# Four of sixteen token chunks transposed by DMA instead of TensorE in an attention block on eight cores

## The edit

Chunks 9, 11, 13 and 15 are no longer transposed by TensorE and copied by VectorE and ScalarE. SyncE waits until ScalarE has written the chunk's buffer and issues one `dma_start_transpose`, 128x2048 bf16 from `xt_s` into the 16 blocks of 128 tokens in `xn_s`, one such transfer in flight at a time. `v_first` of these chunks waits for the transfer, and so does ScalarE before it overwrites the buffer with chunk tc + 2. The counts on the semaphores of the other chunks are adapted.

```diff
--- before.py
+++ after.py
@@ -27,6 +27,7 @@
 NP = 4
 NX = 4
 LAG = 3
+TURNED = (9, 11, 13, 15)
 EARLY = 4
 JE = 3
 JORDER = list(range(JE, ND)) + list(range(JE))
@@ -91,6 +92,11 @@
 def sums_of(n):
 
     return (n // NT) * (NT - 1) + max(n % NT, 1)
+
+
+def turned_before(tc):
+
+    return tc - sum(k < tc for k in TURNED)
 
 
 def build():
@@ -186,6 +192,7 @@
 
         cst_ok, bn_ok, mv_ok, ln1_ok, rs_ok, nr_ok, xt_ok = [sem(n) for n in (
             "cst_ok", "bn_ok", "mv_ok", "ln1_ok", "rs_ok", "nr_ok", "xt_ok")]
+        ld_xt = sem("ld_xt")
         tr_mm, xa_ok, xb_ok, v_mm, v_ev, ar_mm, ar_ev = [sem(n) for n in (
             "tr_mm", "xa_ok", "xb_ok", "v_mm", "v_ev", "ar_mm", "ar_ev")]
         mask_ok, hmt_ok = sem("mask_ok"), sem("hmt_ok")
@@ -209,6 +216,13 @@
             e.dma_start(out=eye_s, in_=eye_d).then_inc(ld_eye, 16)
             e.dma_start(out=bb_s, in_=bb_d).then_inc(ld_bb, 16)
             e.dma_start(out=first_s, in_=first_d).then_inc(ld_first, 16)
+            for i, tc in enumerate(TURNED):
+                e.wait_ge(xt_ok, tc + 1)
+                if i > 0:
+                    e.wait_ge(ld_xt, 16 * i)
+                e.dma_start_transpose(
+                    out=xn_s.rearrange("p (c t) -> p c t", c=ND)[:, :, tc * 128:(tc + 1) * 128],
+                    in_=xt_s[tc % 2]).then_inc(ld_xt, 16)
             for j in range(ND):
                 if j == 0:
                     e.wait_ge(av_mm, NT * 3 * GH)
@@ -300,7 +314,7 @@
                                        rs_s[:, 2 * tc + 1:2 * tc + 2], ALU.mult, ALU.mult).then_inc(nr_ok, 1)
 
             def xn_half(tc):
-                v.wait_ge(tr_mm, 2 * tc + 1)
+                v.wait_ge(tr_mm, 2 * turned_before(tc) + 1)
                 v.tensor_copy(xn_s.rearrange("p (c t) -> p c t", c=ND)[:, 0:8, tc * 128:(tc + 1) * 128],
                               SC[tc % 2][:, 0:NB].bitcast(BF16).rearrange("p (c t) -> p c t", c=8)).then_inc(xa_ok, 1)
 
@@ -323,7 +337,7 @@
             for tc in range(EARLY, NT + LAG):
                 if tc + 3 < NT:
                     stats(tc + 3)
-                if tc + 1 < NT:
+                if tc + 1 < NT and tc + 1 not in TURNED:
                     xn_half(tc + 1)
                 if tc + 3 < NT:
                     shift(tc + 3)
@@ -437,14 +451,16 @@
                              bias=cst_s[:, 1:2], scale=-0.5).then_inc(rs_ok, 1)
 
             def xn_half(tc):
-                s.wait_ge(tr_mm, 2 * tc + 2)
+                s.wait_ge(tr_mm, 2 * turned_before(tc) + 2)
                 s.copy(xn_s.rearrange("p (c t) -> p c t", c=ND)[:, 8:16, tc * 128:(tc + 1) * 128],
                        SC[tc % 2][:, NB:2 * NB].bitcast(BF16).rearrange("p (c t) -> p c t", c=8)).then_inc(xb_ok, 1)
 
             def center(tc):
                 s.wait_ge(nr_ok, tc + 1)
-                if tc >= 2:
-                    s.wait_ge(tr_mm, 2 * (tc - 1))
+                if tc - 2 in TURNED:
+                    s.wait_ge(ld_xt, 16 * (TURNED.index(tc - 2) + 1))
+                elif tc >= 2:
+                    s.wait_ge(tr_mm, 2 * turned_before(tc - 1))
                 s.activation(xt_s[tc % 2], xst[tc % NX], AF.Identity, bias=nr_s[:, tc:tc + 1],
                              scale=rs_s[:, 2 * tc + 1:2 * tc + 2]).then_inc(xt_ok, 1)
 
@@ -505,8 +521,8 @@
             def transposes(tc):
                 t.wait_ge(xt_ok, tc + 1)
                 if tc >= 2:
-                    t.wait_ge(xa_ok, tc - 1)
-                    t.wait_ge(xb_ok, tc - 1)
+                    t.wait_ge(xa_ok, turned_before(tc - 1))
+                    t.wait_ge(xb_ok, turned_before(tc - 1))
                 for half in range(2):
                     dst = SC[tc % 2][:, half * NB:(half + 1) * NB].bitcast(BF16)
                     for c in range(8):
@@ -525,10 +541,12 @@
                     if own >= 2:
                         t.wait_ge(ar_ev, own - 1)
                 for c in range(ND):
-                    if c == 0:
-                        t.wait_ge(xa_ok, tc + 1)
-                    if c == 8:
-                        t.wait_ge(xb_ok, tc + 1)
+                    if tc in TURNED and c == 0:
+                        t.wait_ge(ld_xt, 16 * (TURNED.index(tc) + 1))
+                    if tc not in TURNED and c == 0:
+                        t.wait_ge(xa_ok, turned_before(tc) + 1)
+                    if tc not in TURNED and c == 8:
+                        t.wait_ge(xb_ok, turned_before(tc) + 1)
                     if tc == 0 and c % 4 == 0:
                         t.wait_ge(ld_wv[c // 4], 16)
                     m = t.matmul(fbank(tc), lhsT=xn(c)[:, tc * 128:(tc + 1) * 128],
```

## The program it belongs to

```python
xn = (x - mean(x)) / sqrt(var(x) + 1e-5)              # x: [4, 2048, 2048] float32
q, k, v = heads(xn @ Wq.T), heads(xn @ Wk.T), heads(xn @ Wv.T)   # 16 heads of 128
attn = softmax(q @ k.T * 128 ** -0.5) @ v
base_out = xn @ W_base.T + b_base
onehot = one_hot(argmax(xn @ router_W.T), 8)
h = einsum('bsd,erd->bser', xn, A) * onehot[..., None]
delta = einsum('bser,eor->bso', h, Bw)
return x + attn @ Wo.T + base_out + delta * 2.0
```

## Where the time went without the edit

| | |
|---|---|
| time, median of 3 runs | 1082.18 us (1081.11 to 1298.92) |
| profiled execution, its own time | 1081.1 us |
| its span on the slowest core | 1079.5 us (all cores: 1077.2 to 1079.5) |
| granted TensorE clock, mean of a core | 0.993 to 0.995 |
| TensorE matmul busy | 1041.4 us, 96% of the span |
| VectorE busy | 363.3 us, 34% |
| ScalarE busy | 387.9 us, 36% |
| chain of waits that ended last | 95% TensorE, 2% DMA, 1% ScalarE, 1% VectorE |

### One profiled run, no edit

The page is one execution under the profiler, slowest core; times in us unless marked ns, Lnnn a source line. Parts: engine busy times, 40 slices in busy tenths (PEclk is TensorE's granted clock), DMA queues, the critical chain, the costliest instruction groups (busy, mean ns, idle before and its releaser), DMA issues.

```text
span 1079.5 us, 14097 instructions; the slowest of 8 cores (1077.2 to 1079.5 us)
## 1 busy us (share of the span) xinstructions
PE 1041.4 (96%) x5064; PEld 482.1 (45%) x5064; DVE 363.3 (34%) x577; ACT 387.9 (36%) x370; POOL 52.2 (5%) x102
## 2 busy tenths in 40 slices
PE   2799999999999999999999999999999999999998
PEld 1366444444444444444444444444444444444443
DVE  2575143333333433333343333334443510111011
ACT  2677044334334543333363344335556510000000
POOL 2010010000000000000000000000000000000000
PEclk9899999999999999999999999999999999999999
DMA  9886072202025210202221202026201555667621
GB/s 187 264 214 158 1 117 40 40 1 39 2 39 79 40 27 14 39 1 40 39 49 31 40 0 40 10 67 120 40 1 26 93 138 125 146 149 154 137 59 69
DMA packets 21522, 77.53 MB, mean 72 GB/s; under 512 B 2768, under 2 KB 2768, under 8 KB 19408
## 3 DMA queue, kind: packets, MB, share of 16 engines
q0 software_dynamic: 14112, 59.81, 28.8%
q1 hardware_dynamic: 2736, 8.43, 2.6%
q10 hardware_dynamic: 4608, 8.39, 2.2%
HBM read 111.26 MB, written 8.39 MB: 111 GB/s over the span
## 4 chain that ended last, share of the span: by engine, by line
PE 95%; DMA 2%; ACT 1%; DVE 1%; issue 1%; POOL 0%; ACTq 0%; DVEq 0%; POOLq 0%
PE FB L581 20%; PE FB L587 15%; PE FB L584 10%; PE AV L624 10%; PE SC L608 10%; PE SC L673 5%; PE FB L673 5%; PE FB L534 5%; PE FB L664 4%; PE SC L664 4%; DMA wv_s<-wv 2%; PE FB L593 2%; PE SC L513 1%; PE AV L539 1%; PE SC L632 1%
## 5 line engine op out<-in xcount | busy, mean ns | idle before, releaser
L489 ACT ACTIVATE p<-SC,cst_s 128x1024 bf16<-128x1024 f32 x256 | 284.6, 1114 | 391.3 <-PE SC L608 353.5
L581 PE MATMUL FB<-xn_s,wk 128*128 128x512 bf16 x1024 | 238.6, 379 | 0.8 <-DVE v L370 0.8
L587 PE MATMUL FB<-wv_s,xn_s 128*128 128x512 bf16 x768 | 179.6, 379 | 0.0
L405 DVE TENSOR_TENSOR sum<-sum,p 128x1024 bf16<-128x1024 bf16 x224 | 153.9, 687 | 41.0 <-ACT p L489 31.2
L624 PE MATMUL AV<-p,v 128*128 128x512 bf16 x512 | 152.3, 379 | 3.4 <-ACT p L489 3.4
L581 PEld LDWEIGHTS FB<-xn_s,wk 128*128 128x128 bf16 x1024 | 100.1, 98 | 121.5 <-issue 0.9
L608 PE MATMUL SC<-q,k 128*128 128x512 bf16 x512 | 152.1, 379 | 1.1 <-DVE q L368 0.9
L584 PE MATMUL FB<-xn_s,wq 128*128 128x512 bf16 x512 | 124.2, 379 | 0.0
L587 PEld LDWEIGHTS FB<-wv_s,xn_s 128*128 128x128 bf16 x768 | 75.2, 98 | 90.6
L366 DVE CAST k<-FB 128x512 bf16<-128x512 f32 x64 | 44.3, 692 | 175.9 <-PE FB L581 175.9
L370 DVE CAST v<-FB 128x512 bf16<-128x512 f32 x48 | 33.2, 692 | 147.2 <-PE FB L587 147.2
(11 more groups left out here) (78 smaller groups left out, 610.7 us busy)
## 6 DMA issues: line engine op xcount, KB each, us to landing
attn_s<-x POOLq DMA_DIRECT2D x16, 1024.0 KB, 9.0
wv_s<-wv POOLq DMA_DIRECT2D x16, 512.0 KB, 14.1
wk<-wk POOLq DMA_DIRECT2D x16, 512.0 KB, 6.8
wq<-wq POOLq DMA_DIRECT2D x16, 512.0 KB, 8.8
v<-xr SPq DMA_DIRECT2D x16, 512.0 KB, 4.8
y<-v ACTq DMA_DIRECT2D x32, 256.0 KB, 3.7
wv_s<-wb POOLq DMA_DIRECT2D x10, 512.0 KB, 8.0
wv_s<-wo POOLq DMA_DIRECT2D x6, 512.0 KB, 10.2
```

The source lines that it names most:

```text
L405: v.tensor_add(sum_s[h % 2], sum_s[h % 2], p_s[n % NP]).then_inc(p_sum, 1)
L489: s.activation(p_s[n % NP], SC[n % 2], AF.Exp, bias=cst_s[:, 2:3], scale=SCALE).then_inc(p_ex, 1)
L581: m = t.matmul(fbank(n), lhsT=wk_s[a % 2][:, c * DH:(c + 1) * DH], rhs=xn(c)[:, b * NB:(b + 1) * NB], start=(c == 0), stop=(c == ND - 1))
L587: m = t.matmul(fbank(n), lhsT=xn(c)[:, b * 128:(b + 1) * 128], rhs=wv_s[:, c * NB:(c + 1) * NB], start=(c == 0), stop=(c == ND - 1))
```

## Forecast, written ahead of the run

TensorE was taken to bound the stretch: 3.6 us of transposes saved, but four transfers of 40 us in all put chunk 15 at 118.8 us, 8 us later, so 1090 us (0.7% slower); 8 in 10 between 1077 and 1120.

## Timing with the edit

The edit cost 2.5% of the run time.

The changed kernel takes 1108.15 us (median of 4 runs, 1108.14 to 1108.93) against 1081.64 us for the kernel before: ratio 1.0249, 95% interval 1.0236 to 1.0262. It is slower, by 26.5 us.

The account below looks back on a forecast made before the run.

Parts of the forecast that it names:

- That TensorE bounds this stage, and that a loss there is a loss at the end: In the stretch of the change TensorE's instructions stand one behind the other; any gain or loss moves the kernel's end equally.
- The saving, 0.89 us a chunk, 3.6 us in all: Sixteen transposes hold TensorE 0.89 us per chunk; four chunks fewer were to take 3.6 us off TensorE.
- The size of a transfer beside loads, 12 us for chunks 9 and 11: Estimate for each transposing transfer at chunks 9 and 11, where slices show DMA engines 8 and 6 tenths busy.
- The row that the prediction set against this: Plain 512 KB from SyncE's queue land in 4.8 us where DMA engines are little used; wv's in 14.1 us where full.
- The transfers of chunks 13 and 15, 8 us: Estimate for each of the last two transposing transfers, rows cut in 256-byte pieces; all four 40 us in all.
- The chain added up at chunk 15 alone: From chunk 9 ready at 72.2 us, four transfers and three normalisations: chunk 15 lands at 118.8 us, 8 us later than now.
- the average that a transfer may take before TensorE waits: Over the four transfers up to chunk 15's matmuls: 7.1 us on average; beyond that each us of T costs four.
- The way to a clear loss: Transfers of 15 us and over each, ScalarE held behind each wait: 1110 us, clock may fall; slower by over 2%: 0.24.

## Looking back

### Why the prediction was wrong

**Main cause.** The change lost 26.5 us (1081.64 to 1108.15 us, ratio 1.0249) because the transfers of chunks 9 and 11 ran beside GpSimd's loads of x and of weights on the same DMA engines, and took 24.9 and 21.7 us on the slowest core where one without loads beside it takes 4.3 us. TensorE waited 14.4 and 11.3 us for them and then ran 5.9 us slower, its granted clock at 1.2 instead of 2.4 GHz after each gap. With transfers and loads kept apart by waits, the same four transfers took 4.2 to 5.2 us each on all cores and the kernel 1089.8 us; what was still lost there, 8 us, was mostly a wait for chunk 13's transfer, which had been held back for loads.

**That TensorE bounds this stage, and that a loss there is a loss at the end: right.** The projections behind it began 27.0 us later, the span grew by 27.1 us.

**The saving, 0.89 us a chunk, 3.6 us in all: right in kind, not measured alone.** With only chunk 15 by DMA the kernel took 1080.40 us beside 1080.91 and 1081.88 before, which fits and doesn't prove 0.9 us.

**The size of a transfer beside loads, 12 us for chunks 9 and 11: this step failed.** The prediction took the 14.1 us in which a weight load lands as what crowded engines give and put the transposing transfer below it, and it called this an estimate. The two measured 24.9 and 21.7 us on the slowest core, 16.0 to 29.2 over all. Two things were left out of that estimate, though the prediction had the 256-byte pieces in hand.

First, the load packets that the transfer has to let pass. A plain copy in the same pieces took 4.1 us alone and 16.0 to 18.1 us beside a load of x and of weights. In its records 384 load packets of 322 ns and 416 pieces of 31 ns passed in the same 10 us; with 2048 pieces, the loads were through before the pieces were. That the two sorts take turns follows from these counts, and that larger pieces would have done better was not tried.

Second, transposing. Beside a single load of x of 1 MB the plain copy took 8.5 to 9.9 us, the transposing transfer 16.4 to 19.1. Of the load's 128 packets 14 then took over 2 us, up to 7.8, and beside the plain copy none over 1.7. Why a transposing transfer holds them up, no run here shows.

The row that the prediction set against this, plain 512 KB in 4.8 us "where the DMA engines are little used", was read too kindly as well: eight of those sixteen loads landed in 4.0 to 4.5 us in slices that show 5 to 7 tenths busy, nearly the 6 to 8 tenths at chunks 9 and 11. The busy share of a slice of 27 us doesn't tell what one transfer meets.

The Trainium skill says, in DMA: Bandwidth & Descriptors, section Queues, rings and completion order, that each DMA engine goes round-robin between its queues, and drains a whole packet, typically 9 to 17 descriptors, from one before it switches. The nearly equal counts agree with turns; how many pieces go in a turn they don't tell. The Trainium skill says, in Advanced Engine Details and Errata, section X-Bar Transpose (TRN2), that transposing DMAs are as fast as regular ones; alone they are here (4.3 us against 4.1 for the same pieces plain), beside loads they are not.

**The transfers of chunks 13 and 15, 8 us: too long.** They took 4.3 us. The four together came to 55.2 us instead of 40.

**The chain added up at chunk 15 alone: right for its landing, short for TensorE.** The prediction let the four transfers, each of T, and three normalisations follow one another from 72.2 us on: chunk 15 lands at 72.2 + 6.6 + 4T. With the measured 55.2 us for 4T this gives 134.0 us; chunk 15 landed at 134.6. That is 23.2 us after the 110.8 at which its matmuls began before, and so 1105 us by the prediction's own sum: most of the miss is the size of T. The rest is what the sum had no term for. It took 7.1 us as the average that a transfer may take before TensorE waits, but TensorE wants chunk 9 at 81.8 us, some 11 us after it is normalised, and chunk 11 about as long after. It stood still at those two chunks, lost clock, and then had to work off five chunks one behind the other: chunk 15's matmuls began at 137.8 us (141.27, where the projections begin, less 3.46), 3 us after it had landed.

**The way to a clear loss, 15 us and over each with gaps that cost clock, 1110 us: this is what came**, at chunks 9 and 11 only, and it had been given the smaller chance. That its 1110 us lies near the 1108 measured is in part luck: two transfers of 22 to 25 us and two of 4.3 add up to about its four of 15. The other half of that sentence, ScalarE held in order, is not what the loss needs: with buffers of their own for the turned chunks, so that ScalarE never waited for a transfer, the kernel took 1106.3 us, and chunk 9's transfer grew from 27.3 to 38.5 us on one core as more loads ran beside it.

### What to carry to other kernels

Price a DMA that is added to a stretch with loads by the time of the load packets that are in flight with it, on top of its own time alone, and not by its bytes: for the plain copy in small pieces 12.4 us of load packets and 4.1 us alone came near the 18.1 measured. For a transposing transfer that sum was too low here. Look up which transfers are in flight between its issue and the moment it is wanted, and remember that it slows them too. A transposing transfer of 512 KB was 4.3 us where nothing else was in flight, short enough to be hidden, and 16 us or more beside even one load of 1 MB. And for a chain of several, check each link's own deadline: the average deadline hides where the engine stops first.

### What the runs showed of the hardware that was not expected

- A transposing transfer and one 1 MB load that started 0.4 us apart took 16.9 and 16.5 us; alone the transfer takes 4.3 us, and the load beside a plain copy of the same pieces 8.6 us. All packets of that stretch together took about 12 us of each DMA engine's time with the transposing transfer, and about 6 us with the plain copy.
- That load was issued after the transfer (89.3 us, against 88.9) and was the only one in flight with it: being first in time gives no precedence.
- The issue of a transposing transfer occupied SyncE 13.6 us beside many loads (18.7 us in the kernel with buffers of their own) and 1.7 to 3.3 us where loads were kept apart from it; a plain copy of the same 2048 pieces 0.6 to 0.7 us. With the weight loads held back, the issue fell from 13.6 to 2.9 us on one core and the landing only from 24.9 to 22.2 us.
- Cores with the same program took 16.0 to 29.2 us for the same transfer, and their spans spread over 13.7 us (1092.9 to 1106.6), against 2.3 us before.
